# Neighbour sums of a graph layer: one tile per gather instead of pairs padded to the same block

## What was changed

No column is added to make a block's number even. The two columns of a hook can belong to different blocks, so each is summed with three matmuls into its own half of the PSUM tile, and VectorE adds each half to its own block, the second add ordered behind the first. The number of gathers goes from 1660 to 1620: super-block 5 has 60 hooks instead of 80, and the other places keep theirs. `MOST` goes from 243 to 235. Four small vector operations of the sort, which made the number even, are dropped.

```diff
-LAST_HOOKS = 80
+LAST_HOOKS = 60
...
 INC = ALONE + 2 * (FIRST_HOOKS + (NSB - 2) * HOOKS + LAST_HOOKS)
-MOST = -(-SB * (-(-E // P) + 2 * NB - 1) // (NB - 1))
+MOST = -(-SB * (-(-E // P) + NB - 1) // (NB - 1))
...
                 then(dve.scalar_tensor_tensor(met_cols[:, :], first_last[:, 1:2], 1.0, first_last[:, 0:1], ALU.add, ALU.subtract))
-                then(dve.tensor_copy(met_odd[:, :], met_cols[:, :]))
-                then(dve.tensor_scalar(met_odd[:, :], met_odd[:, :], 1, None, ALU.bitwise_and))
-                then(dve.tensor_copy(met_extra[:, :], met_odd[:, :]))
-                then(dve.tensor_tensor(met_cols[:, :], met_cols[:, :], met_extra[:, :], ALU.add))
...
         for n in range(PARTS):
-            last = pe.matmul(sums_ps[at // 2 % 2][:, 0:D], near.is_src[:, at % NEAR_MASKS, :],
-                             near.rows[:, at % RING, n * D:(n + 1) * D], start=(d == 0 and n == 0), stop=(d == 1 and n == PARTS - 1))
+            last = pe.matmul(sums_ps[at // 2 % 2][:, d * D:(d + 1) * D], near.is_src[:, at % NEAR_MASKS, :],
+                             near.rows[:, at % RING, n * D:(n + 1) * D], start=(n == 0), stop=(n == PARTS - 1))
         last.then_inc(near.summed, 1)
...
-        k, at = unit.first(h), unit.place(h, 0)
-        dve.wait_ge(near.summed, k + 2)
-        if not (isinstance(k, int) and k < 1):
-            dve.wait_ge(near.added, k)
-        here = self.keep.acc[:, bass.ds(self.blocks[2 * h % BLOCKS_HELD], 1), :]
-        dve.tensor_tensor(here, self.sums_ps[at // 2 % 2][:, 0:D].rearrange("p (b d) -> p b d", b=1), here,
-                          ALU.add).then_inc(near.added, 2)
+        for d in range(2):
+            k, at = unit.first(h) + d, unit.place(h, d)
+            if d == 0:
+
+                dve.wait_ge(near.summed, k + 2)
+            if not (isinstance(k, int) and k < 1):
+                dve.wait_ge(near.added, k)
+            here = self.keep.acc[:, bass.ds(self.blocks[2 * h % BLOCKS_HELD + d], 1), :]
+            dve.tensor_tensor(here, self.sums_ps[at // 2 % 2][:, d * D:(d + 1) * D].rearrange("p (b d) -> p b d", b=1), here,
+                              ALU.add).then_inc(near.added, 1)
...
-                    pool.wait_ge(near.row_in[u], -(-(INC - u) // RING) * 16)
+                    pool.wait_ge(near.row_in[u], INC // RING * 16)
```

More of the change, by code:

```diff
@@ L228, in load_and_sort @@
         met_cols = s.sb("met_cols", [NB, 1])
-        met_odd = s.sb("met_odd", [NB, 1], I32)
-        met_extra = s.sb("met_extra", [NB, 1])
         tie = s.sb("tie", [NB, 1])
```

## What the kernel has to compute

```python
def _L0_gnn_ref(x, edge_row, edge_col, W1, b1, W2, b2):
    agg = jax.ops.segment_sum(x[edge_col], edge_row, num_segments=N_NODES)
    h = agg + (1.0 + EPS) * x
    h = h @ W1 + b1
    out = h @ W2 + b2
    return out
...
x = x + _L0_gnn_ref(_layernorm(x, axis=-1), src, dst, L0_gnn_W1, ...)
x = x + _L0_ffn_ref(_layernorm(x, axis=-1)[None], L0_ffn_Wr, ...)[0]
x = x + _L1_gnn_ref(_layernorm(x, axis=-1), src, dst, L1_gnn_W_fc, ...)
x = x + _L1_ffn_ref(_layernorm(x, axis=-1)[None], L1_ffn_Wr, ...)[0]
```

## Where the time went without the edit

| | before |
|---|---|
| time, median of 3 | 5510.12 us (5499.53 to 5514.41) |
| time of the profiled execution | 5498.25 us |
| its span | 5496.5 us |
| TensorE matmul busy | 3948.2 us (72%) |
| VectorE busy | 3490.1 us (63%) |
| ScalarE busy | 2144.3 us (39%) |
| GpSimd busy | 3349.9 us (61%) |
| neighbour gathers, x1660 | 513.1 to 2684.9 us |
| neighbour matmuls of the mixture stage, x4230 | 867.7 to 2703.1 us |
| attention gathers, x1664 | from 2947.7 us |

### One profiled run, no edit

The page is one execution under the profiler, slowest core; times in us unless marked ns, Lnnn a source line. Parts: engine busy times, 40 slices in busy tenths (PEclk is TensorE's granted clock), DMA queues, the critical chain, the costliest instruction groups (busy, mean ns, idle before and its releaser), DMA issues. The chain is left out here.

```text
span 5496.5 us, 100606 instructions
## 1 busy us (share of the span) xinstructions
PE 3948.2 (72%) x20393; PEld 3212.0 (58%) x20394; DVE 3490.1 (63%) x10606; ACT 2144.3 (39%) x6831; POOL 3349.9 (61%) x3407
## 2 busy tenths in 40 slices
PE   0113665888787877879796787777777877775598
PEld 0112224666675766667675666666666666664498
DVE  8995334556565655666555666666766666666576
ACT  2210002324243333325363554554545455454454
POOL 0212776777777777777404777777777777777200
PEclk9555557989899999989897777777777677677799
DMA  2102555666666666666514777777777777675100
GB/s 78 40 30 68 157 157 160 184 179 191 192 181 187 188 196 175 193 183 196 122 53 125 180 176 160 160 161 160 162 160 162 161 160 161 160 162 136 33 20 27
DMA packets 550123, 788.19 MB, mean 143 GB/s; under 512 B 198948, under 2 KB 415371, under 8 KB 549703
## 3 DMA queue, kind: packets, MB, share of 16 engines
q0 software_dynamic: 186624, 552.67, 38.3%
q1 hardware_dynamic: 363204, 232.08, 17.1%
HBM read 739.22 MB, written 38.76 MB: 142 GB/s over the span
## 5 line engine op out<-in xcount | busy, mean ns | idle before, releaser
L1018 POOL DMA_INDIRECT near_rows<-xn_dram,first_nodes x1660 | 1630.9, 982 | 550.6 <-issue 373.2
L2014 POOL DMA_INDIRECT att_gathered<-rows_dram,att_cols x1664 | 1583.6, 952 | 524.0 <-issue 410.4
L2122 PE MATMUL att_sums_ps<-att_gathered,att_is_dst 128*128 128x260 f32 x3328 | 1273.5, 520 | 296.4 <-issue 158.1
L2122 PEld LDWEIGHTS att_sums_ps<-att_gathered,att_is_dst 128*128 128x128 f32 x3328 | 760.8, 253 | 425.8 <-issue 217.5
L2094 ACT ACTIVATE att_gathered<-att_gathered 128x64 f32<-128x64 f32 x3328 | 871.9, 332 | 0.0
L2111 PEld LDWEIGHTS att_node_ps<-keep_node,att_to_edge 128*128 128x128 f32 x3328 | 657.4, 247 | 312.0 <-issue 224.6
L1034 PE MATMUL mix_near_ps<-near_rows,near_is_src 128*128 128x256 bf16 x4230 | 657.7, 285 | 225.5 <-DMA near_rows<-xn_dram,first_nodes 155.6
L2111 PE MATMUL att_node_ps<-keep_node,att_to_edge 128*128 x3328 | 543.2, 273 | 197.4 <-DVE att_to_edge L2034 197.4
L1583 ACT ACTIVATE mix_hidden<-mix_wide,w_bn 128x448 f32<-128x448 f32 x448 | 324.1, 723 | 805.7 <-PE mix_wide L1428 801.8
L1079 DVE TENSOR_TENSOR first_acc<-mix_near_ps,first_acc 128x256 f32 x705 | 297.3, 422 | 526.7 <-PE mix_near_ps L1034 463.2
L1034 PEld LDWEIGHTS mix_near_ps<-near_rows,near_is_src 128*128 128x128 bf16 x4230 | 362.8, 101 | 450.5 <-issue 263.3
(11 more groups left out here) (325 smaller groups left out, 6763.7 us busy)
## 6 DMA issues: line engine op xcount, KB each, us to landing
att_rows<-dst_list SPq DMA_DIRECT2D x832, 128.0 KB
mix_weights<-in_L_ffn_W SPq DMA_DIRECT2D x112, 256.0 KB
att_gathered<-rows_dram,att_cols POOLq DMA_INDIRECT x1664, 3.3
near_rows<-xn_dram,first_nodes POOLq DMA_INDIRECT x1660
mix_weights<-in_L_ffn_Wo SPq DMA_DIRECT2D x56, 256.0 KB
att_cols<-pair_list SPq DMA_DIRECT2D x832, 2.0 KB
xn_dram<-prep_parts SPq DMA_DIRECT2D x7, 1344.0 KB
rows_dram<-mix_rows SPq DMA_DIRECT2D x49, 132.0 KB
```

The lines of the kernel that those rows point to most:

```text
L1018: pool.indirect_dma_start(out=near.rows[:, t % RING, :], out_offset=None, in_=keep.xn_dram[:, :], in_offset=bass.IndirectOffsetOnAxis(ap=k ...
L2014: pool.indirect_dma_start(out=gathered[:, u, g, :], out_offset=None, in_=keep.rows_dram[:, :], in_offset=bass.IndirectOffsetOnAxis(ap=cols ...
L2122: last = pe.matmul(sums_ps[u % TILES][:, 0:ROW], is_dst[:, u % MASKS, g, :], gathered[:, u % ASLOTS, g, 0:ROW], start=(g == 0), stop=(g == ...
```

## Timing with the edit

The edit hardly moved the run time (+0.22%).

| | kernel before | changed kernel |
|---|---|---|
| time, median | 5512.1 us (16 runs) | 5522.39 us (16 runs) |
| ratio | 1 | 1.0022, 95% interval 1.0015 to 1.0030 |
| time of the profiled execution | 5498.25 us | 5513.69 us |
| its span | 5496.5 us | 5511.9 us |
| VectorE busy | 3490.1 us | 3773.5 us |

The change makes the kernel slower, by 0.22%, some 12 us. The forecast was 5488 us and faster, in a range of 5455 to 5530: the measured time lies inside the range, but the time moved the other way.

The account below looks back on a forecast made before the run. TensorE was taken to set the pace in super-block 5, with the second add mostly hidden in VectorE's waits. 5510 us less 35 for removed hooks plus 13 for later masks gave 5488 us, range 5455 to 5530.

Parts of the forecast that it names:

- 35 us for 20 hooks that go out of super-block 5: Super-block 5, where TensorE sets the pace: 20 x 6 matmuls x 0.275 us, 33 us, about 35 with small gaps, saved.
- 13 us for the second add: Mixture stage: the second add delays later masks, so TensorE's mask waits cost 10 to 30 us more; 13 taken.
- within 0.3%: Whole kernel: the outcome that the time stays within 0.3% of the kernel before, chance 0.27.
- The 92 to 94%: Super-block 5: TensorE 92 to 94% busy at full clock, so TensorE and not the gathers sets the pace.
- waiting for gathered rows: Super-block 5: the 40 gathers end earlier by more, but were said not to be what that block waits for.
- some 280 us of adds: VectorE: a second add of 0.422 us per pair, 685 more less 20 removed hooks, mostly in its waits for TensorE's sums.
- The case that the forecast made for the other side: Five middle super-blocks: ordered adds make VectorE late in every hook, mask waits nearly double, about 5545 us; slower: chance 0.19.

## Afterwards

### Why the prediction was wrong

The forecast was 5488 us: 5510, less 35 us for 20 hooks that go out of super-block 5, plus 13 us for the second add. The changed kernel took 5522.39 us, 1.0022 of the kernel before (1.0015 to 1.0030). That lies inside the forecast's range of 5455 to 5530 us and within 0.3%, which had a chance of 0.27; but the time rose, and the forecast was that it falls.

**The gain came out at its size, in part by luck.** Six matmuls of about 0.275 us for each of 20 hooks, where TensorE is 92 to 94% busy, made 33 to 35 us. With only those hooks taken out of the kernel before, it ran at 0.9933 (0.9916 to 0.9949) of its time, 37 us faster, and super-block 5 went from 264.3 to 235.1 us. But the working was not right. It added up the 0.275 us that one matmul lasts, and matmuls overlap: in super-block 5 480 of them kept TensorE busy for 69.7 us, and 360 for 51.1, so the 120 are 18.6 us. The 92 to 94% are those of two stretches of 50 us; over the whole super-block TensorE was 84% busy (222.79 of 264.3 us), and more than half of its gain of 29.2 us was idle time, among it 6.8 us of waiting for gathered rows, which the forecast had put at nothing. In the changed kernel that super-block took 243.0 us, about 8 us more than with the shorter list alone.

**The term that failed is the 13 us for the second add; it measured about 49 us** (the 0.22% by which the kernel is slower and the 0.67% that the shorter list gave, of 5512 us). The main cause of the slowdown is the wait that puts the second add behind the first. It cost 0.54% to 0.68%, 30 to 37 us (29 us by plain times in the pair that differs by it alone):

- With the second add sent to a fixed block and no wait between the two, the changed kernel ran at 0.9968 (0.9955 to 0.9980) of the kernel before.
- With only the wait put back into that kernel it ran at 1.0036 (1.0023 to 1.0048).
- The rest, 0.35% or 19 us, is what else the change brings, above all the second add without a wait: 0.9968 against 0.9933. One such add in the kernel before, with all its 1660 gathers, cost 0.57% (0.40 to 0.73%), so 19 us is rather low for it. The smaller constant of the load, which may give a few us back, is in the 19 and not in that run.

**How the term was mis-sized.** The forecast put some 280 us of adds, 0.422 us each, into the time in which VectorE waits, and took as their price that TensorE's waits for VectorE's masks grow by a tenth to a quarter, 10 to 30 us, of which it chose 13. Two things in that were wrong, and a third was left out. First, an add takes VectorE only 0.34 us from start to next start when nothing waits; two without a wait take 0.67 us, with the wait 0.80 us, and with the block taken from a register as well 0.90 us (medians). The second add costs 0.56 us of VectorE's stream and not 0.42. The Trainium skill, VectorE: DVE Perf Modes, section The DRAIN you can't avoid, has eight copies take the same time with a semaphore after each as with one after the last; read as a rule for waits, the order would be free. The measured 0.80 against 0.67 us says that waiting is not. The same section says that an operation which reads what the one just before wrote is not safe without the semaphore or one VectorE operation between, and two adds into the same block are that; no run here left the wait out for two such adds, or put another operation between them.

Second, the wrong waits were looked at. The weight loads' waits for masks fell, from 107.7 to 79.7 us between 1000 and 2500 us. TensorE's matmuls waited more for the adds to free the neighbour tile (21.7 to 59.5 us) and for VectorE to take the expert sums out of PSUM (2.9 to 31.3 us). VectorE works in program order, so what stands behind a hook comes later, and the neighbour sums and the expert sums have two tiles each, so TensorE can be only one ahead. The growth of these waits shows where, and does not measure the loss: with the wait and a fixed block, in a kernel just as slow, they were 45.5 and 16.7 us, and without the wait 37.0 and 8.2 us.

Third, VectorE's queue had a costly step that the forecast did not look at: the load of ten block numbers into registers every fifth hook, with a median of 2.28 us. Without this load the wait cost 0.18% (0.9956, 0.9940 to 0.9972, against 0.9938, 0.9916 to 0.9960), with it 0.54% to 0.68%. So the two seem to cost more together than apart, by a margin hardly wider than the noise of four runs on three chips. VectorE's idle time with no releaser before the first add, from 1000 to 2500 us, was 0.9 us without the load, 51.4 us with it, and 75.1 us with load and wait. A reading that fits is that VectorE's queue, which runs ahead and starts the load while adds are still under way, stands at the wait once a hook, so more of the load lies bare. The traces give this a part only: the time in which a load ran and VectorE did nothing else rose from 95.1 to 104.6 us in that window, about 10 us. What makes up the rest of the wait's 30 to 37 us stays open. The Trainium skill, Runtime: NRT & Kernel Launch, section Instruction fetch mechanics, gives about 200 ns per register for a load into registers; it speaks of loads from HBM, and here the numbers lie in SBUF. The trace is near it for ten registers: a median of 2.28 us in the kernel before and the changed one, of 1.79 and 1.80 us in the two with a fixed block for the second add.

**The other rivals.** Occupancy alone does not explain it: two adds of half the width, still ordered, hold VectorE for 0.64 us and gave 1.0003 (0.9987 to 1.0018), while two full adds without the wait hold it for 0.67 us and gave 0.9968 (0.9955 to 0.9980). The register address of the second add lengthens the pair, but no cost in time is seen: with a fixed block and the wait the kernel was no faster (1.0036, 1.0023 to 1.0048) than the changed kernel (1.0022). The smaller constant for the load of a super-block's sums took TensorE's wait for it from 30.0 to 5.3 us over four super-blocks; with the old constant put back the wait was there again (29.9 us) and the ratio was 1.0039 (1.0026 to 1.0052), some 9 us more with intervals that overlap. It was not in the sum of the forecast and did not need to be.

**The case that the forecast made for the other side was half right.** It said that the second add, ordered behind the first, would make VectorE late in every hook, that TensorE's waits for masks would nearly double, and that the time would be 5545 us. The order was the cost. The mask waits fell, and the time was 5522.39 us. Slower by more than 0.3% had a chance of 0.19, because VectorE was 60% busy and waited 394.3 us in 1500 for TensorE. A share of busy time was taken for slack. Half of that waiting did vanish (to 201.0 us), so most of the added work was hidden, and the stage became longer all the same; that the delay falls at single points of a stream in program order, and not evenly, is how I read it.

### What to carry to other kernels

Price an added instruction by what it does to its engine's queue, from start to next start, and price a wait for the instruction just before apart from the work: here it cost more than the add that it holds back (30 to 37 against 19 us). Look in that queue also for loads into registers and other slow steps; here the wait was cheaper without them (10 to 14 us). Idle time of an in-order engine between two others takes work in, but not for nothing: ask who stands behind the new instruction and how many tiles it has to wait behind. Where work is split so that two results no longer share a destination, the saving in padding (here 37 us) has to pay for an ordered second update in every step (here 49 us).

### What the runs showed of the hardware

- A VectorE add of 128x256 f32 from PSUM lasts 0.42 us but lets the next instruction start after 0.34 us (medians, as the following). Two take 0.67 us to the next start without a wait between, 0.80 us with a wait for the first one's result, 0.90 us when the second's block also comes from a register.
- Halving the width takes the add from 0.42 to 0.29 us only, and an ordered pair from 0.90 to 0.64 us.
- A wait for the add just before, once in each of 810 hooks, cost 0.68% of the kernel (0.9968 to 1.0036, each against the kernel before on its own chip), though it holds VectorE only 0.13 us longer each time.
- The load of ten numbers into registers, before each fifth hook, took 1.06 to 3.04 us, 2.28 us in the median, in the kernel before. Taking it out gave 0.30% without the wait between the adds (0.9968 to 0.9938, intervals that overlap) and 0.80% with it (1.0036 to 0.9956). VectorE did nothing else for about half of the load's time (114.6 of 199.6 us between 1000 and 2500 us, in the kernel before).
